# Context splits placed one group earlier and an output-weight preparation cut into five pieces, in a fused perceiver kernel

**Profiler page.** One profiled execution on the slowest core, in us unless ns is written; L12 is line 12 of the kernel. 1 busy time (PEld: TensorE's weight loads), 2 busy tenths in 40 slices (PEclk: granted clock), 3 DMA queues, 4 the chain that ended last, 5 costly groups with the idle time before them and its releaser, 6 DMA issues.

```text
span 966.3 us, 26727 instructions
## 1 busy us (share of the span) xinstructions
PE 918.6 (95%) x10791; PEld 649.2 (67%) x10791; DVE 760.3 (79%) x2022; ACT 582.1 (60%) x1556; POOL 211.8 (22%) x157
## 2 busy tenths in 40 slices
PE   4999999999999999999999999999999999688998
PEld 3766676777677767776777677767766665354886
DVE  7577687778777877787778777877789999856895
ACT  4365666666566656666666666656667555543774
POOL 3112211231123102210221122112211110101697
PEclk9999999999999999999999999999999999698999
DMA  8211211121112111111111111112111101693591
GB/s 221 96 45 45 35 45 45 45 35 45 45 47 34 45 45 50 30 45 45 54 26 45 46 54 26 46 45 57 23 45 46 23 3 27 197 343 114 200 357 43
DMA packets 85645, 69.13 MB, mean 72 GB/s; under 512 B 55425, under 2 KB 75793, under 8 KB 82065
## 3 DMA queue, kind: packets, MB, share of 16 engines
q1 hardware_dynamic: 85136, 67.41, 23.7%
q10 hardware_dynamic: 384, 0.00, 0.0%
HBM read 67.14 MB, written 0.26 MB: 70 GB/s over the span
## 4 chain that ended last, share of the span: by engine, by line
PE 76%; DVE 10%; POOL 4%; ACT 3%; issue 3%; DMA 1%; SPq 1%; POOLq 0%; DVEq 0%; ACTq 0%
PE bank_v L477 14%; PE bank_k L482 13%; PE bank_v L482 11%; PE bank_k L477 11%; PE bank_s L508 9%; PE bank_o L537 8%; DVE prob L1019 3%; POOL expert_lo L976 3%; PE bank_s L730 3%; ACT prob L803 2%; PE bank_t L508 2%; DVE probT L1030 2%; DMA raw<-in_ctx_rest 1%; DVE nm_raw L1040 1%; POOL c_lo L935 1%
## 5 line engine op out<-in xcount | busy, mean ns | idle before, releaser
L803 ACT ACTIVATE prob<-prob,neg_max 128x384 f32<-128x384 f32 (+2 forms) x576 | 330.2, 577 | 243.4 <-DVE neg_max L1046 243.4
L1019 DVE CUSTOM_DVE_ANT_0 prob<-bank_s,mask_sb,neg_max 128x384 f32<-128x384 f32 (+2 forms) x288 | 155.9, 579 | 141.1 <-PE bank_t L508 112.5
L935 POOL TENSOR_TENSOR c_lo<-raw,c_hi 128x512 fp32r<-128x512 f32 (+1 forms) x96 | 123.1, 1286 | 537.1 <-ACT c_hi L769 537.1
L1030 DVE STREAM_TRANSPOSE probT<-prob 128x1536 f32<-128x1536 f32 (+2 forms) x144 | 234.4, 1628 | 3.9 <-ACT prob L803 2.0
L1019 DVE CUSTOM_DVE_ANT_0 prob<-bank_t,mask_sb,neg_max 128x384 f32<-128x384 f32 (+2 forms) x288 | 155.2, 576 | 0.0
L508 PE MATMUL bank_s<-k_ring,q_sb 32*32 32x384 f32 (+1 forms) x2048 | 114.0, 485 | 8.0 <-DVE nm_raw L1019 8.0
L508 PE MATMUL bank_t<-k_ring,q_sb 32*32 32x384 f32 (+1 forms) x2048 | 115.6, 485 | 0.0
L803 ACT ACTIVATION_READ_ACCUMULATOR prob<-prob,neg_max 128x1 f32 x576 | 109.5, 190 | 0.0
L537 PEld LDWEIGHTS bank_o<-probT,v_ring 128*32 128x32 f32 x3200 | 86.1, 112 | 22.5 <-issue 20.4
L537 PE MATMUL bank_o<-probT,v_ring 128*32 128x128 f32 (+1 forms) x3200 | 96.3, 276 | 1.0 <-DVE probT L1030 1.0
L477 PE MATMUL bank_v<-c_hi,wk_hi 128*128 128x512 f32 (+1 forms) x228 | 94.6, 415 | 2.1 <-POOL c_lo L935 1.7
(11 more groups left out here) (234 smaller groups left out, 1445.0 us busy)
## 6 DMA issues: line engine op xcount, KB each, us to landing
raw<-in_ctx_rest SPq DMA_DIRECT2D x24, 1024.0 KB, 5.0
expert<-in_wg SPq DMA_DIRECT2D x16, 512.0 KB, 5.5
expert<-in_wu SPq DMA_DIRECT2D x16, 512.0 KB, 6.5
expert<-in_wd SPq DMA_DIRECT2D x16, 512.0 KB, 7.8
mask_sb<-in_mask SPq DMA_DIRECT2D x112, 48.0 KB, 2.3
wk_nat<-in_wkT SPq DMA_DIRECT2D x4, 256.0 KB, 5.9
wv_nat<-in_wvT SPq DMA_DIRECT2D x1, 1024.0 KB, 8.0
wq_nat<-in_wq SPq DMA_DIRECT2D x4, 256.0 KB, 8.8
```

Of the source, the lines that this page charges most:

```text
L803: nc.scalar.activation(held, held, ACT.Exp, bias=neg_max[s % 2][:, n:n + 1], scale=-1.0, accum_out=row_sum[s % 2][:, n:n + 1]).then_inc(pr ...
L935: nc.gpsimd.tensor_tensor(c_lo[c % 2][:, cc, 0:w], raw[c % 2][:, cc, 0:w], c_hi[c % 2][:, cc, 0:w].bitcast(F32), ALU.subtract)\
L1019: nc.vector.tensor_tensor_reduce(out=prob[u % PROB_SLOTS][:, r, 0:w], in0=ps_head[r][:, 0:w], in1=mask_sb[:, t, 0:w], scale=-1.0, scalar=n ...
L1030: nc.vector.transpose(probT[:, pair_slot(p), :, 0:tiles_of(s), Q * (u % 2):Q * (u % 2 + 1)], prob[u % PROB_SLOTS][:, :, 0:cols_of(s)] .rea ...
```

**Timings so far.**

| | before |
|---|---|
| median of 3 runs | 967.5 us (966.21 to 968.71) |
| profiled execution, its own time | 967.99 us |
| span of the profile | 966.3 us |
| PE busy (share of the span) | 918.6 us (95%) |
| DVE busy | 760.3 us (79%) |
| ACT busy | 582.1 us (60%) |
| POOL busy | 211.8 us (22%) |
| mean granted TensorE clock | 0.982 |
| PE in the chain that ended last | 76% |

**Computes.**

```python
x = x + xattn(layernorm(x), ctx_2048, mask, ...)   # 12,544 context rows, 16 heads
x = x + gated_linear_attention(layernorm(x), ...)  # 128 tokens, 8 heads
x = x + moe(layernorm(x), ...)                     # 16 experts, top 2

def xattn(x, cond, mask, wq, bq, wk, bk, wv, bv, wo, bo):
    q = w8a8_linear(x, wq, bq)                     # rows of x and of wq rounded to -127..127
    k = cond @ wk.T + bk
    v = cond @ wv.T + bv
    attn = softmax(q @ k.T / sqrt(D) + mask)       # per head
    return w8a8_linear(attn @ v, wo, bo)

def quant_weight(w):
    s = max(max(abs(w), axis=1) / 127, 1e-8)
    return clip(round(w / s), -127, 127), s
```

**Patch.** For every chunk but the last of an inner block (`_late`), the fourth quarter is split behind the same group as the third, three groups ahead of the chunk's first group; it was two ahead. The last chunks of inner blocks keep their places. The quantisation of `wo` takes five steps (pairs 1 to 5) in place of four, with the maximum, the scaling and the rounding each in two halves, and the two turnings of `wo` by TensorE and their copies by ScalarE come one pair later.

```diff
@@ SPLITS
-        SPLITS.setdefault(first_group(_c) - (4, 3, 2, 2)[_k] if _late else first_group(_c) - 5 + _k, []).append((_c, _k))
+        SPLITS.setdefault(first_group(_c) - ((4, 3, 2, 2) if _late else (5, 4, 3, 3))[_k], []).append((_c, _k))
@@ TensorE; the same two numbers also in ScalarE's copies to woT
-                if p == WO_STEP + 4:
+                if p == WO_STEP + 5:
                     pe.wait_ge(wo_scale_kept, 1)
                     pe.wait_ge(wo_ready, 1)
                     turn_weight(wo_q, ("a",), (0, 1)).then_inc(wo_turned, 1)
-                if p == WO_STEP + 5:
+                if p == WO_STEP + 6:
                     pe.wait_ge(wo_kept, 1)
                     turn_weight(wo_q, ("a",), (2, 3)).then_inc(wo_turned, 1)
@@ VectorE, wo_step(n)
                 if n == 0:
                     dve.wait_ge(wo_landed, 16)
-                    scales(scale, inverse, wo_nat[:, :, :], CC)
+                    nc.vector.tensor_reduce(scale[:, 0:2], wo_nat[:, 0:2, :], AX.X, ALU.max, apply_absolute_value=True)
                 elif n == 1:
-                    for k in range(CC):
-                        nc.vector.tensor_scalar(wo_nat[:, k, :], wo_nat[:, k, :], inverse[:, k:k + 1], ROUND,
-                                                ALU.mult, ALU.add)
+                    link(nc.vector.tensor_reduce(scale[:, 2:4], wo_nat[:, 2:4, :], AX.X, ALU.max, apply_absolute_value=True))
+                    link(nc.vector.tensor_scalar(scale, scale, 1.0 / QMAX, EPS_Q, ALU.mult, ALU.max))
+                    link(nc.vector.reciprocal(inverse, scale))
+                elif n == 2:
                     for k in range(CC):
                         ins = nc.vector.tensor_copy(wo_scale_w[:, k, :], scale[:, k:k + 1].to_broadcast([P, P]))
+                    ins.then_inc(wo_scale_ready, 1)
+                    for k in (0, 1):
+                        ins = nc.vector.tensor_scalar(wo_nat[:, k, :], wo_nat[:, k, :], inverse[:, k:k + 1], ROUND,
+                                                      ALU.mult, ALU.add)
                     link(ins)
-                    nc.vector.memset(col[:, 9:10], 0.0).then_inc(wo_scale_ready, 1)
-                elif n == 2:
-                    rounded(wo_q[:, :, :], wo_nat[:, :, :]).then_inc(wo_ready, 1)
                 elif n == 3:
+                    rounded(wo_q[:, 0:2, :], wo_nat[:, 0:2, :])
+                    for k in (2, 3):
+                        ins = nc.vector.tensor_scalar(wo_nat[:, k, :], wo_nat[:, k, :], inverse[:, k:k + 1], ROUND,
+                                                      ALU.mult, ALU.add)
+                    link(ins)
+                elif n == 4:
+                    rounded(wo_q[:, 2:4, :], wo_nat[:, 2:4, :]).then_inc(wo_ready, 1)
                     dve.wait_ge(wo_scale_turned, 1)
                     nc.vector.tensor_copy(wo_scale_b[:, :], bank["a"][:, :]).then_inc(wo_scale_kept, 1)
```

**After the run.** Faster: a run takes 1.3% less time than it did.

The changed kernel takes 953.93 us (median of 4 runs, 953.87 to 955.67), the kernel before beside it 966.86 us. The ratio is 0.9868, with a 95% interval of 0.9849 to 0.9887, so between 10.9 and 14.6 us less.

A forecast was written before the change was run, and what follows sets the result against it. TensorE was taken to bound the kernel wherever the change acts, so what counts is which waits go. Splits 6.8 plus weights 2.8 gave 9.6 us less, 958.0 us, range 955.0 to 962.5.

The forecast's parts named there:

- Six waits of 1.2 us go whole, 7.3 us: Blocks 2 to 7, first chunk: TensorE's six waits for GpSimd's low quarter each vanish whole, gaining 7.3 us.
- the alternating bank: Sign read from the profile: with one-block spacing, it fits the six waits to the first chunk of blocks 2 to 7.
- About 0.5 us turns up elsewhere: Of the 7.3 us gained from the splits, perhaps 0.5 us reappears elsewhere, leaving 6.8.
- The weights give 2.8 us: Early pairs: halving the 2.25 us reduction and cutting the rounding removes TensorE idleness and lower clock, about 2.8 us.
- the lower clock: From 60 to 65 us, the clock of 0.74 after the reduction's wait goes: 0.26 of 5 us, or 1.3 us.
- Cutting the rounding takes away its wait of 0.91 us: Between 80 and 85 us, TensorE's 0.91 us idle behind 3.5 us of rounding mostly goes.
- The first block gains by the weights alone: Early in the kernel only the weights gain, about 2.8 us; the splits' gain was counted from 110 us on.
- A wait of 1.7 us before the late chunk of block 1 stays: Block 1, late chunk: TensorE's wait of 1.7 us remains, so nothing is gained there.
- The way to the other side, exponentials pushed back at each block's start: Block starts: later exponentials delay scores and lower the clock, 2.3 us in each of six blocks, giving 972 us; slower 0.02.

**Why the prediction was right in direction and too small.**

The main cause of the outcome is the moved quarter. The kernel before stopped TensorE once in each of six blocks, 1.22 us each time, for a low part that GpSimd could only begin once ScalarE had waited for VectorE and come through two exponentials and a copy. With the fourth high part taken right behind the third, all six waits vanish: blocks 1 to 6 take 563.9 us in place of 571.3, and this part alone brings the kernel to 0.9930 of its time (0.9911 to 0.9950). The second cause is VectorE's unbroken reduction of 2.25 us over the output weights in the first block, block 0. Halving only the reduction, with one more step in all, brings the kernel to 0.9964 (0.9947 to 0.9982) and block 0 from 87.3 to 82.8 us.

Point by point:

- *Six waits of 1.2 us go whole, 7.3 us.* Right: blocks 1 to 6 are 7.4 us shorter. Only the alternating bank was misread: all six waits are at `bank_k`.
- *About 0.5 us turns up elsewhere.* Mis-sized: 1.35 us, all in the last inner block, block 7, which grows from 80.6 to 81.9 us. It has only two projection groups in most pairs, so VectorE sets its pace: it is busy 74.7 of 81.9 us there, and with half of that block's masking left out the block takes 77.0 us. What makes it longer is GpSimd: with the last two low quarters of a chunk back to back, small copies of VectorE run into the last one. At one chunk they take 1.66 us in place of 0.55, at the other 0.78 in place of 0.54, together the 1.35 us. The moved quarter alone gives the same copies and the same 81.9 us; the weights' five pieces alone leave the block at 80.6. No run takes away the overlap by itself.
- *The weights give 2.8 us.* This is the step that failed. It counted the idle time of two waits, 0.99 us and about 0.5 of 0.91, and the lower clock. The weights' preparation in five pieces, with the context's splits as before, shortens block 0 by 4.7 us in the traces. The term left out is the scores behind a wait: VectorE frees the banks head by head, so they take 1.54 us in place of 0.55 (1.48 behind the second wait) while TensorE reads as busy, about 1 us at each of two waits. The clock was also put too low, at 1.3 us from a mean over 5 us, though it stayed down a little longer (0.92 in the next 5 us); the twelve matmuls concerned take 4.53 us in place of 2.94, so 1.6. The Trainium skill, "Perfetto Trace Analysis", section "Identifying the Most-Contended Engine", says that TensorE's matmul busy share is no good measure of how near the engine is to its best. The trace agrees: the scores behind the first wait count as 1.54 busy us, for work that takes 0.55 when nothing holds it.
- *Cutting the rounding takes away its wait of 0.91 us.* The wait went, but the cut was not needed for it. With the maximum halved and the rounding left whole, one pair later, TensorE does not idle behind it, and block 0 takes 82.8 us against 82.6 with all five pieces. In the kernel before, small copies of VectorE ahead of the rounding had also been held up by GpSimd, 1.65 us in place of 0.55; in the later pair they were not.
- *The first block gains by the weights alone.* Missed: 1.2 us more come from the splits. With only the weights changed, TensorE idles 0.75 us at the fourth context chunk for the chunk's last low part, and the scores of one pair take 0.92 us in place of 0.55; in the whole change neither happens. With the splits alone block 0 is 0.6 us shorter.
- *A wait of 1.7 us before the late chunk of block 1 stays.* Right: 1.6 us.
- *The way to the other side, exponentials pushed back at each block's start.* It did not come: in blocks 1 to 6 no wait of TensorE is left.

The terms as measured: 4.7 + 1.2 + 7.4 - 1.35 = 12.0 us, where 9.6 were forecast. The two traces are 14.1 us apart. The other 2.1 us lie in stretches that the change leaves alone: 1.8 us less at the start, 1.0 more in the last block and 1.3 less behind it. At the start it is the clock: in the trace before it was granted at 0.83 between 20 and 30 us, and at 1.00 in the traces of the changed kernel and of six other kernels with the same code up to there. In the last block the granted clock was 0.85 before and 0.80 after, and over all eight traces that stretch varies from 66.4 to 67.9 us. That these are chance is inferred; the timed difference, 12.9 us with an interval of 10.9 to 14.6, fits 12.0. Chance has a part in the time lying below the range: the forecast started from 967.5 us, and 12.0 us less than that is 955.5, just inside its range; beside the changed kernel the kernel before took 966.86 us.

**What to carry to other kernels.**

Where a pipelined engine waits once per block for a chain of small steps, look at whether the last step sits behind unrelated work in an in-order queue; moving it one slot up can remove the whole wait. Cost a wait by the marks around it, not by its idle time: it brings drawn-out instructions that count as busy, and perhaps a lower clock. When one delay goes, read which wait the earlier arrival uncovers, and in which block another engine sets the pace, for the gain comes only as far as that. When pieces of one engine are put back to back, look at what small work of another falls into them: here that gave back 1.35 of 7.4 us.

**What was not expected of the hardware.**

VectorE's small copies and GpSimd's low quarters (128x512, 1.3 us) do not run side by side. A copy of 32x8 takes 0.17 us. In block 7 of the changed kernel one that started with a low quarter under way ended only with it: it took 1.27 us, from 735.99 to 737.26, and the quarter ended at 737.24. VectorE's masking out of PSUM, 0.61 us a piece, took no longer during the same quarters. One such overlap lengthened block 7, and others, in block 0, set the length of the first wait: 0.61 us where the copies ahead of it took 0.55 us, 0.99 us where they took 0.92.

The lower clock does not belong to one wait. In the kernel before it followed the wait of 0.99 us at 60 us and not the one of 0.91 us at 82. With the first wait filled with matmuls, or only 0.61 us long, it followed the second (0.92 us), where the granted clock was 0.66 between 80 and 85 us. So filling one of the two waits gave nothing (ratio 1.0003, 0.9985 to 1.0021), while the kernels with neither wait ran that whole stretch at 1.00. Near the start, a wait of 1.93 us was followed by the lower clock in the kernel before, and one of 1.97 us in the kernel with only the maximum in pieces was not. The Trainium skill, "TensorE: Matmul & The Clock Gate", Part 1, says that when the clock is released varies from run to run with the phase of a monitor that runs freely; the two waits just named, of nearly one length and with different outcomes, fit that, but they concern a fall of the clock and not its release, and one trace of each kernel does not show how often either case comes.
